# Second cross-attention: two buffers for the contexts, two projection quarters placed behind the context pairs

## The diff under test

`o_T` gets a second buffer in the second cross-attention, used by odd steps; it lies where the folded query weights' inputs lay. `context` now does one pair per call. Of the four quarters of a step's projection, the first two stay between the query blocks; in turns 2 to 8 the third goes behind the first context pair and the fourth behind the second. The last turn keeps all four together. The first cross-attention has the same order and the same buffer as before.

```diff
@@ -166,6 +166,7 @@
         sm_e = view("C", 52, [B, S])
         mask_u8 = view("C", 60, [B, S], U8)
         o_T = view("C", 56, [4, HALF])
+        o_Ts = [[o_T, o_T], [o_T, view("A", 0, [4, HALF])]]
         p_T = view("B", 44, [4, 256])
 
 
@@ -646,7 +647,7 @@
                     for n in range(4):
                         own = paired(layer, it) and n < 2
                         b = ps[:, 4 + n, :] if own else bank(("o", it, n))
-                        act.activation(o_T.rearrange("p a (t s n) -> p t s a n", s=2, n=S)[:, n],
+                        act.activation(o_Ts[layer][it % 2].rearrange("p a (t s n) -> p t s a n", s=2, n=S)[:, n],
                                        b.rearrange("p (s a n) -> p s a n", s=2, a=4), ACT.Copy)\
                             .then_inc(sem(tag + "_c_free") if own else freed, 1)
 
@@ -1098,33 +1099,29 @@
                                                 sm_t[:, at:at + 2, :].rearrange("p a b -> p (a b)"), ident[:, :])
                         last.then_inc(filled, 1)
 
-                def context(it):
-                    pe.wait_ge(sem(tag + "_free_dve"), turns[("pT", it, 1)][2])
-                    if paired(layer, it):
-                        pe.wait_ge(sem("x0_raw"), it + 1)
-
-                    def half_batch(b, r, m, s):
-                        mov = p_T[64 * r:64 * r + 64, :, 128 * m + S * s:128 * m + S * s + S]
-                        return pe.matmul(b.rearrange("p (s a q) -> p s a q", s=2, a=4)[:, s],
-                                         ctxn[64 * r:64 * r + 64, 4 * (it // 4) + 2 * m + s, :], mov,
-                                         start=True, stop=True)
-
-                    for m in range(2):
-                        own = paired(layer, it) and m == 0
-                        banks = [ps[:, 4 + r, :] if own else bank(("o", it, 2 * m + r)) for r in range(2)]
-                        for s in range(2):
-                            for r in range(2):
-                                last = half_batch(banks[r], r, m, s)
-                                if s and not own:
-                                    last.then_inc(filled, 1)
-                        if own:
-                            last.then_inc(sem(tag + "_c"), 1)
+                def context(it, m):
+                    if m == 0:
+                        pe.wait_ge(sem(tag + "_free_dve"), turns[("pT", it, 1)][2])
+                        if paired(layer, it):
+                            pe.wait_ge(sem("x0_raw"), it + 1)
+                    own = paired(layer, it) and m == 0
+                    banks = [ps[:, 4 + r, :] if own else bank(("o", it, 2 * m + r)) for r in range(2)]
+                    for s in range(2):
+                        for r in range(2):
+                            mov = p_T[64 * r:64 * r + 64, :, 128 * m + S * s:128 * m + S * s + S]
+                            last = pe.matmul(banks[r].rearrange("p (s a q) -> p s a q", s=2, a=4)[:, s],
+                                             ctxn[64 * r:64 * r + 64, 4 * (it // 4) + 2 * m + s, :], mov,
+                                             start=True, stop=True)
+                            if s and not own:
+                                last.then_inc(filled, 1)
+                    if own:
+                        last.then_inc(sem(tag + "_c"), 1)
 
                 def project_out(it, t):
                     if t == 0:
                         pe.wait_ge(sem(tag + "_free_act"), turns[("o", it, 3)][2])
                     for a in range(4):
-                        last = pe.matmul(tiles2(2 * (it // 4) + t // 2)[:, t % 2, :], o_T[:, a, 128 * t:128 * t + 128],
+                        last = pe.matmul(tiles2(2 * (it // 4) + t // 2)[:, t % 2, :], o_Ts[layer][it % 2][:, a, 128 * t:128 * t + 128],
                                          wvo[:, 4 * (it % 4) + a, :], start=(it % 4 == 0 and a == 0 and t % 2 == 0),
                                          stop=(it % 4 == 3 and a == 3), skip_group_check=True)
                     if t % 2 and it % 4 == 3:
@@ -1139,7 +1136,7 @@
                                 keys(it, a)
                                 if it < 2:
                                     fold(4 * it + a)
-                        if it >= 2:
+                        if it >= 2 and (layer == 0 or it == 9 or a < 2):
                             project_out(it - 2, a)
                         beside(it, f"head {a}")
                     if it < 8 and layer == 0:
@@ -1153,8 +1150,11 @@
                     if it < 8 and layer == 1:
                         scores(it)
                     beside(it, "context")
-                    if 1 <= it <= 8:
-                        context(it - 1)
+                    for m in range(2):
+                        if 1 <= it <= 8:
+                            context(it - 1, m)
+                        if layer == 1 and 2 <= it <= 8:
+                            project_out(it - 2, 2 + m)
                     if it < 8 and layer == 0:
                         scores(it)
```

## The program it belongs to

```python
x = x + mamba(layernorm(x)); x = x + cross0(layernorm(x), ctx); x = x + experts(layernorm(x))
x = x + self_attention(layernorm(x))
x = x + cross1(layernorm(x), ctx, mask)        # the change acts here
x = x + quantized_ffn(layernorm(x))

def cross1(text, ctx, mask, Wq, Wk, Wv, Wo):   # text (16, 64, 256), ctx (16, 64, 128)
    q = (text @ Wq).reshape(B, T, 16, 128)     # 16 heads
    k = (ctx @ Wk).reshape(B, S, 8, 128)       # 8 key/value heads, each used by two heads
    v = (ctx @ Wv).reshape(B, S, 8, 128)
    scores = where(mask, q . k / sqrt(128), -inf)
    attn = nan_to_num(softmax(scores))
    return (attn . v).reshape(B, T, 2048) @ Wo
```

## Baseline

| what | value |
|---|---|
| median of 3 runs | 973.59 us (969.18 to 973.95) |
| profiled execution: time, span | 972.89 us, 971.1 us |
| TensorE (PE) busy | 853.5 us, 88% of the span |
| VectorE (DVE) busy | 576.3 us, 59% |
| ScalarE (ACT) busy | 432.7 us, 45% |
| chain that ended last: PE share | 60% |
| the projection's matmuls (L1127), both cross-attentions | 122.0 us busy, 512 records, 386 ns each |
| mean granted TensorE clock | 0.956 |

### Its profile

How to read it: one execution, slowest core, us unless ns; L and a number is a source line. 1 busy time by engine, 2 the same in 40 slices (tenths; PEclk the granted TensorE clock), 3 DMA queues, 4 the chain that set the end, 5 groups by cost and what they waited for, 6 DMA issues and landing times.

```text
span 971.1 us, 12406 instructions
## 1 busy us (share of the span) xinstructions
PE 853.5 (88%) x5114; PEld 521.0 (54%) x5114; DVE 576.3 (59%) x705; ACT 432.7 (45%) x642; POOL 279.8 (29%) x128
## 2 busy tenths in 40 slices
PE   6688797886988999999998999999899799889867
PEld 3233232332454466666666766666786566666635
DVE  3799899899981333333335545547963544444587
ACT  3774565644516555545653111224553322222276
POOL 0199798898840000000000000001019960000000
PEclk9899899898999999999999999999699999999889
DMA  9566756568944000000000340020000000000001
GB/s 303 154 187 173 186 165 173 153 173 214 247 123 174 1 1 1 1 1 1 0 1 1 117 182 0 1 94 38 3 3 1 1 1 1 1 1 1 1 0 44
DMA packets 20120, 70.91 MB, mean 73 GB/s; under 512 B 3072, under 2 KB 4736, under 8 KB 18816
## 3 DMA queue, kind: packets, MB, share of 16 engines
q1 hardware_dynamic: 20064, 70.12, 24.5%
HBM read 66.31 MB, written 3.41 MB: 72 GB/s over the span
## 4 chain that ended last, share of the span: by engine, by line
PE 60%; DVE 12%; ACT 9%; issue 7%; POOL 6%; DMA 6%; SPq 0%; POOLq 0%; DVEq 0%; ACTq 0%
PE ps L1039 12%; PE ps L1127 11%; PE ps L1202 6%; PE ps L1186 5%; PE ps L1086 3%; PE ps L1108 3%; POOL region_c L404 3%; DMA region_b<-m_rows 3%; PE ps L928 2%; DVE ps L1561 2%; ACT region_c L649 2%; PE ps L1044 2%; DVE region_c L1566 2%; DMA region_c<-m_rows 2%; PE ps L880 2%
## 5 line engine op out<-in xcount | busy, mean ns | idle before, releaser
L1127 PE MATMUL ps<-region_c 128*128 128x256 f32 x512 | 122.0, 386 | 2.2 <-ACT region_c L649 2.2
L1127 PEld LDWEIGHTS ps<-region_c 128*128 128x128 f32 x512 | 99.2, 194 | 39.3 <-issue 24.6
L404 POOL TENSOR_TENSOR region_c<-region_c,region_b 128x1024 f32<-128x1024 f32 x42 | 102.8, 2453 | 57.2 <-DMA region_b<-m_rows 45.0
L421 POOL TENSOR_TENSOR x<-x,region_a 128x2048 f32<-128x2048 f32 x1 | 4.5, 4524 | 384.7 <-DVE xn L1475 384.7
L928 PE MATMUL ps<-region_c,ident 128*128 128x512 f32 x168 | 86.7, 643 | 15.4 <-DVE region_c L1540 8.2
L1566 DVE TENSOR_TENSOR_SCAN region_c<-region_c,ps 128x1024 f32<-128x1024 f32 x43 | 97.8, 2283 | 1.2
L1643 DVE COPY region_b<-ps 128x512 f32<-128x512 f32 x32 | 21.3, 688 | 98.8 <-PE ps L1097 98.8
L1561 DVE TENSOR_TENSOR ps<-ps,region_c 128x1024 f32<-128x1024 f32 x52 | 63.2, 1215 | 7.6 <-PE ps L916 7.5
L1039 PE MATMUL ps<-xnT,region_c 128*128 128x512 f32 x128 | 62.7, 620 | 4.0 <-ACT region_c L649 4.0
L649 ACT ACTIVATE region_c<-ps 128x512 f32<-128x512 f32 x64 | 34.1, 598 | 66.4 <-PE ps L1108 66.4
L1039 PE MATMUL ps<-xnT,region_a 128*128 128x512 f32 x128 | 62.4, 611 | 0.8 <-ACT region_c L621 0.8
(11 more groups left out here) (221 smaller groups left out, 1569.8 us busy)
## 6 DMA issues: line engine op xcount, KB each, us to landing
region_b<-m_rows SPq DMA_DIRECT2D x43, 512.0 KB, 5.0
region_c<-m_rows SPq DMA_DIRECT2D x21, 512.0 KB, 4.8
xn<-m_brows SPq DMA_DIRECT2D x12, 512.0 KB, 4.5
region_a<-in_x_wo SPq DMA_DIRECT2D x2, 2048.0 KB, 13.2
m_rows<-region_b SPq DMA_DIRECT2D x4, 512.0 KB, 5.6
region_a<-in_x_wq SPq DMA_DIRECT2D x8, 256.0 KB, 7.5
region_b<-in_f_fc SPq DMA_DIRECT2D x1, 2048.0 KB, 7.8
region_b<-in_f_proj SPq DMA_DIRECT2D x1, 2048.0 KB, 12.9
```

What stands on the lines that cost most here:

```text
L404: pool.tensor_tensor(m_hc[u % 3], m_h[u % 3], m_cb[u % 3], ALU.mult).then_inc(sem("m_hc"), 1)
L1127: last = pe.matmul(tiles2(2 * (it // 4) + t // 2)[:, t % 2, :], o_T[:, a, 128 * t:128 * t + 128], wvo[:, 4 * (it % 4) + a, :], start=(it % ...
```

## Timing with the edit

The edit saved 1.4% of the run time.

The kernel takes 957.78 us (median of four runs, 956.08 to 961.60). The ratio is 0.9857 with a 95% interval of 0.9819 to 0.9896: faster by 10.1 to 17.6 us, 13.9 in the middle. The profiled execution took 961.60 us, the slowest of its four, with a span of 959.8 us against 971.1.

What follows compares the result with a forecast made beforehand. TensorE was taken to bound the second cross-attention. Six steps at 1.3 us give 7.7 us and the last step about 1 more: 973.6 - 8.7, predicted as 965.0 us, range 960.5 to 970.0.

Steps and rivals of the forecast that it cites:

- a middle step: Second cross-attention, steps with queries: a net gain of 1.3 us a step, over six steps 7.7 us.
- What bounds the stage: Second cross-attention: TensorE bounds it, pausing 1.26 us before the second context pair and 0.65 us before the next queries.
- The new wait for softmax: Before the transposes: TensorE arrives at 841.34, probabilities are ready at 842.17, so it waits about 1.1 us, weights' start included.
- The stretch from the first pair to the queries: Second cross-attention: grows from 4.18 to about 5.2 us with two quarters moved in, while the query stretch loses 3.44 us.
- the step without queries: Last step of the second cross-attention: bound by the softmax of the step before, it gives about 1 us more.
- The clock: Second cross-attention: one dipped step took 22.8 us at clock 0.93; fewer pauses may spare one such dip, none counted.
- The feared loss: Second cross-attention: the new wait keeps clock 0.93 in all steps, late softmax cancels the gain: about 980 us; slower, chance 0.05.

## Afterwards

### Why the gain was larger than predicted

**The cause.** The forecast was 965.0 us, 8.7 less than before; measured were 957.78 us, some 14 less. The change gains twice in the second cross-attention, whose profiled time fell by 11.3 us. Its order takes about 7 us: a middle step falls from 21.04 to 20.14 us, because projection quarters now run while ScalarE empties the banks. And it ends most of the dips, stretches in which TensorE's granted clock falls towards its lower level, 1.2 of 2.4 GHz: worth 4.4 us. Filling the pauses of the old order with matmuls of zero weights, which shortens no undipped step, made the kernel faster by 4.9 us (2.2 to 7.6) and the profiled stage by 6.1 (160.8 to 154.7 us). With fillers in both orders the new one was faster by 7.3 us. The second buffer alone left the stage at 160.7 us with the same dips.

**What bounds the stage: right.** The prediction took TensorE for the bound, pausing 1.26 us before the second context pair and 0.65 us before the next queries for ScalarE's copies. From the second step on both pauses went, as forecast.

**The new wait for softmax: right.** With two quarters less between the queries, TensorE was forecast to wait about 1.1 us for the probabilities ahead of their transposes; the trace shows about 0.9 us in each middle step, for VectorE's last softmax operation. It gives back about half of what the filled pauses bring. With only one quarter moved, behind the first pair, the wait is gone, a step takes 19.93 us and the kernel 958.6 us, no slower than with two.

**The stretch from the first pair to the queries: mis-sized.** With a quarter behind each context pair the prediction had 5.2 us, taking 0.9 us for a pair. The trace has 5.88: 1.06 us from each pair to its quarter, and 1.93 and 1.83 us from a quarter to what follows, instead of 1.72. So a middle step gains 0.9 us and not 1.3. Without any dip the stage is 154.7 us in the old order and 147.8 in the new (18.64 us to the second transposes in the change, 129.18 from there with its pauses filled): 6.9 us, where the prediction's sum was 8.7. The first step gives 2.45 us of that, since two quarters leave it and none stand behind its pairs yet, five middle steps 0.9 each, and the step without queries 1.1, near the 1 forecast; the end, where two of the quarters now stand, takes 1.2 longer. By itself this error made the forecast gain too large.

**The clock: the step that failed.** The prediction saw one dipped step of 22.8 us at a granted clock of 0.93, said that fewer pauses may spare it, and put nothing into the sum. In the profiled execution before, two steps dipped, by 1.8 and 1.7 us, and the end of the stage too; after, only the end. Stage against stage the clock gives 6.1 us before and 1.65 after (149.5 less 147.8), 4.4 us of the 11.3. The Trainium skill, "TensorE: Matmul & The Clock Gate", section "A second HAM failure mode: psum-queue depth-cycling", tells of a bf16 kernel in which short idling between groups of matmuls, as PSUM banks take turns, made the clock swing between half and full. The trace of the kernel before agrees, in float32: in a dipped step, behind pauses of 1.26 and 0.65 us at the turn of two banks, the next query block had a granted clock of 0.59 and took 3.05 us where it otherwise takes 1.72. Four other steps with the same pauses did not dip.

**The feared loss did not come.** The prediction's way to about 980 us was that the new wait would keep the clock at 0.93 in all steps. In the profiled execution all steps behind it held 1.00.

**What stays open.** The stage accounts for 11.3 us, the runs for 13.9 (10.1 to 17.6). The interval holds both. The profiled execution after was the longest of its four, at a mean granted clock of 0.957 against 0.964 to 0.966 in the others, and two executions of one kernel differed by 7.1 us ahead of this stage, so the rest needs no cause in the change, but none is shown. Through the 75 runs of all seven kernels a line of time against mean granted clock, with one slope for all, falls by 0.70 us per 0.001. At equal clock the change lies 8.5 us below the kernel before, with a standard error of 1.0, and the filled old order 0.6 below, with one of 0.7. That is the same split, order and clock; the 1.6 us between 6.9 and 8.5 is within the scatter.

Which pause brings the dip was not settled. With one quarter moved, behind either pair, so that one pause stayed open, the profiled steps behind the first held 1.00; but in both of these executions the first step had dipped, to 0.86, and no trace shows the old order with open pauses behind such a first step. The comparison for the clock rests on executions whose first step held 1.00: two with the old order and open pauses, which dipped alike, one with the pauses filled, without a dip, and one with the change, which dipped only at the end.

### What to carry to other kernels

Where TensorE waits for banks to be emptied, independent matmuls of another step fill the wait, but they are missing where they stood: follow the other engine's chain from its trigger to its consumer, and move only as many as that chain leaves room for. Count the dipped stretches in the windows before predicting; if they stand behind the pauses that the change fills, their time belongs into the sum, at some fraction. Fillers with zero weights separate the clock's part of a gain from the order's.

### What the hardware showed that was not expected

- With pauses of 1.26 and 0.65 us around a context pair of 1.13 us the granted clock fell towards the 1.2 GHz level (0.59 over 3.05 us) in two of six steps of the profiled execution before, at 1.8 and 1.7 us each; with the pauses filled it did not.
- Behind the same wait of 3.0 us for softmax, the stage's first transposes took 1.09 us in four of the eight profiled executions and 1.97 us in the other four, whose first step came out about 2.7 us longer (23.76 us against 21.09 in the same kernel).
- The same code ahead of the stage took 754.91 us in one execution and 762.02 in another, so medians of four runs are known to a few microseconds only.
- A 128x256 quarter between context pairs takes 1.83 to 1.93 us to the next piece, against 1.72 between queries.
